# Two runs instead of one for a key tile's product with the values in the second attention

### What does this kernel compute?

```python
pos = jnp.arange(Tt)[None, :] - jnp.arange(Tt)[:, None]
idx = jnp.clip(pos + TB_LEN // 2, 0, TB_LEN - 1)
tp = jnp.squeeze(time_bias[:, :, idx], axis=1)[None, None]
scores = jnp.einsum('bhqd,bhkd->bhqk', Q, K) / jnp.sqrt(jnp.float32(hd))
scores = scores + jax.nn.sigmoid(et_gate) * tp + is_gate
attn = jax.nn.softmax(scores, axis=-1)
context = jnp.matmul(attn, V)
```

### What does the change do?

In the second attention the eight products of a place are no longer issued together behind the third score unit of the next place. The four of the first head stand behind the next place's first score unit, the four of the second head behind its third. Each run waits for its own head's exponentials; the count of finished places goes up with the second run. The assumed cost in the spreading of the `max` jobs changes with it. The first attention keeps its order.

```diff
             for u in range(UNITS):
                 pieces.append(("score", g, r, kt, u))
-                if u == UNITS - 2 and p:
-                    pieces.append(("pv", *places[p - 1]))
-        pieces.append(("pv", *places[-1]))
+                if causal and u == UNITS - 2 and p:
+                    pieces.append(("pv", *places[p - 1], (0, 1)))
+                if not causal and u % 2 == 0 and p:
+                    pieces.append(("pv", *places[p - 1], (u // 2,)))
+        pieces += [("pv", *places[-1], x) for x in (((0, 1),) if causal else ((0,), (1,)))]
...
-                return 4 * (512 * (r + 1) - max(kt * P, 512 * r) if causal else 512) + V_EXTRA
+                return 4 * (512 * (r + 1) - max(kt * P, 512 * r) if causal else 256) + V_EXTRA
...
-            def times_v(pe, g, r, kt):
+            def times_v(pe, g, r, kt, heads):
 
                 n = unit_no(g, r, kt, 0)
-                pe.wait_ge(probs_ready, n + UNITS)
-                if kt == 0:
+                pe.wait_ge(probs_ready, n + 2 * heads[-1] + 2)
+                if kt == 0 and heads[0] == 0:
...
-                    for k in range(2):
+                    for k in heads:
...
-                mm.then_inc(pv_done, 1)
+                if heads[-1] == 1:
+                    mm.then_inc(pv_done, 1)
```

### Where does the old version spend its time?

The page is one execution under the profiler, slowest core; times in us unless marked ns, Lnnn a source line. Parts: engine busy times, 40 slices in busy tenths (PEclk is TensorE's granted clock), DMA queues, the critical chain, the costliest instruction groups (busy, mean ns, idle before and its releaser), DMA issues. The chain is left out here.

```text
span 3063.9 us, 48850 instructions
## 1 busy us (share of the span) xinstructions
PE 2494.0 (81%) x17539; PEld 1597.0 (52%) x17539; DVE 1589.9 (52%) x2943; ACT 1280.8 (42%) x2738; POOL 480.2 (16%) x550
## 2 busy tenths in 40 slices
PE   4674999999975189999983869999999999983375
PEld 2341444444434189999982515555555555543353
DVE  4586666666634211111116667677676776615533
ACT  0241655555551023333321616565565565650032
POOL 7351000000011711111110000000000000001443
PEclk6785999999995599999996959999999999995577
DMA  4245434433201322422313762232232232004255
GB/s 114 82 144 131 73 65 65 65 61 63 50 16 27 114 97 91 148 92 92 115 56 130 236 115 33 40 61 43 38 62 43 38 53 50 19 13 120 90 157 192
DMA packets 216135, 252.20 MB, mean 82 GB/s; under 512 B 38349, under 2 KB 166429, under 8 KB 215766
## 3 DMA queue, kind: packets, MB, share of 16 engines
q1 hardware_dynamic: 175126, 171.30, 25.3%
q0 software_dynamic: 19776, 44.22, 4.5%
q10 hardware_dynamic: 20992, 33.56, 3.3%
HBM read 276.12 MB, written 87.74 MB: 119 GB/s over the span
## 5 line engine op out<-in xcount | busy, mean ns | idle before, releaser
L1045 ACT ACTIVATE attn_prob<-attn_ps_scores_and_out 128x512 f32<-128x512 f32 (+3 forms) x1792 | 882.8, 555 | 710.5 <-PE attn_ps_scores_and_out L968 316.3
L777 DVE CUSTOM_DVE_ANT_0 attn_junk<-attn_ps_aux,all_bias_strip 128x1024 bf16<-128x1024 f32 x512 | 617.2, 1224 | 216.2 <-PE attn_ps_aux L755 211.3
L755 PE MATMUL attn_ps_aux<-attn_k_rows,attn_q_rows 96*128 96x512 bf16 (+3 forms) x1792 | 528.5, 377 | 110.3 <-DMA attn_k_rows<-qk_parts 68.5
L958 PE MATMUL attn_ps_scores_and_out<-attn_q_rows,attn_k_rows 122*128 122x512 bf16 (+4 forms) x1792 | 580.5, 363 | 12.6 <-ACT attn_prob L1045 8.3
L771 DVE TENSOR_REDUCE attn_mx<-attn_ps_aux 128x1 f32<-128x640 f32 (+6 forms) x352 | 354.3, 1026 | 130.9 <-PE attn_ps_aux L758 126.9
L968 PE MATMUL attn_ps_scores_and_out<-all_band,all_ident_r 128*128 128x192 f32 (+2 forms) x1280 | 340.8, 361 | 0.0
L755 PEld LDWEIGHTS attn_ps_aux<-attn_k_rows,attn_q_rows 96*128 96x128 bf16 x1792 | 133.0, 100 | 396.9 <-issue 118.3
L1487 ACT ACTIVATE experts_hidden<-experts_ps_hidden,kept_b 128x128 f32<-128x128 f32 x568 | 161.8, 368 | 347.2 <-PE experts_ps_hidden L1440 347.2
L968 PEld LDWEIGHTS attn_ps_scores_and_out<-all_band,all_ident_r 128*128 128x128 f32 x1280 | 245.4, 194 | 72.4 <-issue 1.3
L994 PE MATMUL attn_ps_scores_and_out<-attn_prob,attn_v 128*32 128x256 f32 x4096 | 274.5, 385 | 0.7 <-ACT attn_prob L1045 0.7
L1440 PEld LDWEIGHTS experts_ps_hidden<-experts_xT_tile,experts_w 128*128 128x128 f32 x2272 | 266.1, 193 | 7.6 <-DMA experts_w<-L_ffn_W 3.9
(11 more groups left out here) (237 smaller groups left out, 2565.9 us busy)
## 6 DMA issues: line engine op xcount, KB each, us to landing
experts_w<-L_ffn_W ACTq DMA_DIRECT2D x142, 1024.0 KB
qk_parts<-proj_part SPq DMA_DIRECT2D x192, 128.0 KB, 2.3
attn_q_rows<-qk_parts SPq DMA_DIRECT2D x192, 128.0 KB, 4.2
attn_k_rows<-qk_parts SPq DMA_DIRECT2D x192, 128.0 KB, 6.6
v_rows<-proj_v_stage SPq DMA_DIRECT2D x16, 1024.0 KB, 4.7
attn_v<-v_rows SPq DMA_DIRECT2D x32, 512.0 KB, 8.0
combine_y_rows<-y_rows SPq DMA_DIRECT2D x24, 512.0 KB, 7.8
experts_x_tile<-x_rows SPq DMA_DIRECT2D x71, 128.5 KB, 2.1
```

What stands on the lines that cost most here:

```text
L755: mm = pe.matmul(cols[:, h, k0:k1], qst[g % G][0:PROD, j + h, qt * P:(qt + 1) * P], kst[g % G][0:PROD, j + h, k0:k1], start=True, stop=True)
L777: dve.tensor_tensor_reduce(junk[:, n % 4, :], bank, t.bias_strip[:, at:at + S], 1.0, NEG, ALU.add, ALU.max, mx[:, g % 2, c:c + 1]).then_in ...
L958: mm = pe.matmul(bank, kst[g % G][0:KS, j, kt * P:(kt + 1) * P], qst[g % G][0:KS, j, q0:q1], start=True, stop=True)
L1045: act.activation(prob[:, n % PROB_SLOTS, at:512], psS[:, n % S_SLOTS, at:512], ACT.Exp).then_inc(probs_ready, 1)
```

### How long did it take before?

| | before |
|---|---|
| median of 3 runs | 3061.12 us (3060.01 to 3070.04) |
| profiled execution, its own time | 3065.63 us |
| its span in the trace | 3063.9 us |
| mean granted TensorE clock | 0.879 |
| TensorE busy (matrix products) | 2494.0 us, 81% of the span |
| VectorE busy | 1589.9 us, 52% |
| ScalarE busy | 1280.8 us, 42% |
| first and last start of L994, the product with the values | 1830.9 and 2746.2 us |

### What was expected?

The prediction took TensorE to bound the second attention and added to 3061 us 84 for the splits and 3 for waits on ScalarE's copy, with nothing given back: 3148 us, between 3090 and 3170.

### What happened to the run time?

New time over old: 1.0239, so slower.

Of four runs each, the median went from 3065.30 us to 3140.39 us (3137.32 to 3147.54). The ratio is 1.0239, with a 95% interval of 1.0207 to 1.0271: the change made the kernel slower by 75 us. The profiled execution took 3143.37 us, with a span of 3141.7 us and a mean granted clock of 0.882 (before 3065.63, 3063.9 and 0.879).

A forecast was written before the change was run, and what follows sets the result against it.

The forecast's parts named there:

- TensorE sets the pace: Second attention, 1830 to about 2746 us: TensorE busy all 200.00 us shown, VectorE 71%, ScalarE 62%, so its added stream counts.
- a steadier ScalarE: Second attention: the change makes ScalarE steadier, but TensorE does not wait for it, so nothing is given back.
- Each split: 255 of 256 key tiles in the second attention: a second way in and out adds 0.33 us each, 84 us.
- the 0.26 us for leaving: After a run of value products: next work starts 0.31 us behind the last start instead of 0.05, about 0.26 us.
- Entering: Behind a pair of bias products: this work follows after 0.51 us, a score product after 0.44, so about 0.07 us.
- The first run's waits for ScalarE's copy of the accumulator: First key tile of an accumulator: up to 0.38 us waited, 31 times, 12 us at most, counted as 3.
- The way to no loss: Value products: 1.00 us is their own pace, the split is free, time near 3056 us; within 0.3% had chance 0.08.

### Why was the prediction right in its direction, and which terms were mis-sized?

The measured loss is 75 us on the median, ratio 1.0239 (1.0207 to 1.0271); the forecast was a loss of 87 us, to 3148 us in all. The main cause is the one it named: TensorE pays for each passage into and out of the products with the values, which fill only 32 columns of the array, and the change adds one passage in and one out for 255 of 256 key tiles. They cost 0.23 us together, 59 of the 74.0 us by which the stage grew; the stage is here the time from the first to the last start of these products. With the same order and the same number of runs, but products over all 128 columns, splitting the run cost 18.8 us of the stage instead of 74.0, and 17.4 of these were waits of another kind. With the two heads put together again, each still with its own wait, the stage was back at 913.5 us (before: 915.3).

Point by point:

- That TensorE sets the pace held. That a steadier ScalarE gives nothing back did not. In 200 us of the stage ScalarE and VectorE are busy less than before (113.55 instead of 123.29 us and 131.32 instead of 142.72) and TensorE 196.53 us, at granted clock 1.00 in both. But TensorE's busy time before, 200.00 of 200.00 us, hid short waits for ScalarE: at 32 places of the stage a score product started 0.05 us after the exponential that frees its PSUM slot, together 4.7 us later than usual. With the exponentials spread more evenly the changed kernel has no such place, so some 5 us came back.
- Each split was to add 0.33 us, 84 us in all: right in kind, too large by 25 us. The step that failed is the 0.26 us for leaving. It took the 0.31 us behind the last start and subtracted 0.05, the average distance of sixteen starts; this supposes that the starts are evenly spread. They are not: four start within 0.02 us, and the next four 0.20 to 0.22 us behind the last of them. What has to be subtracted is this distance between groups, and leaving costs about 0.11 us. The whole shows it best: two runs of 0.57 us against one of 1.00 us add 0.14 us, not 0.26. Entering cost 0.09 us, where 0.07 was forecast. The 0.31 us behind the last start did hold for both lengths.
- The first run's waits for ScalarE's copy of the accumulator were put at 12 us at most and counted as 3: too small. TensorE stood idle for 18.2 us at 31 places, and as distances of starts these waits cost 20 us. With the first run moved later at these places alone the stage fell by 18.2 us. The estimate was made at one place, with 0.38 us there; at 16 of the 31 the wait was 0.8 us.
- That the sum came within 13 us of the stage is in part luck: the three errors, 25 us too much for the passages (84 against 59), 17 too little for the waits (3 against 20) and 5 for what came back (0 against 5), partly cancelled.
- The way to no loss, that 1.00 us is the work's own pace and leaving is free, fell with the timeline: eight instructions would then take 0.50 us and took 0.57. It held a part of the truth: of the 0.31 us behind the last start, 0.20 are the pace of the groups.

The Trainium skill, on the page "TensorEngine Tiling (Array Packing)", in Key Properties under Tiling Modes, says: "Changing tiling mode (not just tile) drains the TensorE". By that rule two passages are added with each further run of 32-column products, and none with products over 128 columns. The traces agree: behind a 32-column run of eight or of sixteen the next product starts 0.31 us after the last start, where the next group of the same run starts after 0.20, and its weight load starts with it; behind a 128-column run it starts after 0.22 us, the distance within the run, and its weight load 0.22 us ahead.

What stays open: what the array does inside during a passage. The traces give its price, and show it for the products over 32 columns and for the output products over 64.

### What carries over to other kernels?

Products that fill part of TensorE's columns are best issued in long runs: where that engine sets the pace, each further run of them between full-width products cost 0.23 us here, however little work stood between. Size such a cost from first start to next work at two lengths of run, not from the gap behind the last start and an average distance of starts: where starts come in groups, here four within 0.02 us and then 0.20 us of none, the average belongs to no gap that exists. Whoever moves work forward in an engine's order should look for the rare waits that it then reaches too early: 31 of them cost some 20 us here, and moving the run later at these places alone took them away. And a pipelined engine that is recorded as busy all the time can still wait: the distance of two starts, held against the usual one, showed 4.7 us that no list of waits had.

### What did the runs show of the hardware that was not expected?

The 32-bit products of 256 columns start in groups: those with 32 columns of weights four at a time, with 64 two, with 128 one. Windows that end early show it, first for the output products over 64 columns in the kernel before, then for the products with the values widened to 128 columns:

```profile
2206.16 0.50 PE L820 MATMUL attn_ps_aux<-all_woP,attn_on 128*64 128x256 f32 x2
...
2206.16 0.71 PE L820 MATMUL attn_ps_aux<-all_woP,attn_on 128*64 128x256 f32 x4
```

```profile
2271.89 0.40 PE L994 MATMUL attn_ps_scores_and_out<-attn_prob,attn_v 128*128 128x256 f32 x1
...
2271.89 0.62 PE L994 MATMUL attn_ps_scores_and_out<-attn_prob,attn_v 128*128 128x256 f32 x2
```

A group took 0.21 to 0.22 us in all three forms (0.64 - 0.42, 0.71 - 0.50 and 0.62 - 0.40). So the average of 0.12 us between the starts of the output products was no price of one start, and the wide form, expected near 3290 us for that reason, took 3668.73 us: sixteen starts of 0.22 us for each key tile are 3.5 us, where four groups of four took 1.00. A row on the page of the kernel before would have told it, the experts' products of the same shape: 257.0 us for 1136 of them, 0.23 us each.

```profile
L1451 PE MATMUL experts_ps_y<-experts_w,experts_hidden 128*128 128x256 f32 x1136 | 257.0, 379 | 0.0
```
